# Preparing two attentions inside the stages ahead of them: turned context and weights, and statistics

### What does this kernel compute?

```python
x = x + _L0_attn_ref(_layernorm(x), ...)          # attention, polynomial memory, then the feed-forward "Feed"
x = x + _L0_xattn_ref(_layernorm(x), ctx_512, Wq, Wkv_expand, Wout)   # cross attention, causal, 16 heads
x = x + _L0_ffn_ref(_layernorm(x), wg, w1, v1, w2)                    # routed experts
x = x + _L1_attn_ref(_layernorm(x), W_in, b_in, W_out, b_out, gamma, beta)   # the "mixer"
x = x + _L1_xattn_ref(_layernorm(x), ctx_512, ctx_512)                # grouped attention, 32 query heads, 8 of keys
x = x + _L1_ffn_ref(_layernorm(x), w_gate, w_up, w_down)              # quantised feed-forward
...
def _layernorm(x, axis=-1, eps=1e-05):
    m = jnp.mean(x, axis=axis, keepdims=True)
    v = jnp.var(x, axis=axis, keepdims=True)
    return (x - m) / jnp.sqrt(v + eps)
...
# cross attention
qp = q @ Wq.T
kv = latent_kv @ Wkv_expand.T
k, v = jnp.split(kv, 2, axis=-1)
...
return out @ Wout.T
# grouped attention
scores = jnp.einsum('bkgsd,bktd->bkgst', qh, kh) * scale
attn = jax.nn.softmax(scores, axis=-1)
out = jnp.einsum('bkgst,bktd->bkgsd', attn, vh)
```

### What does the change do?

Cross attention's q and kv weights and the context are turned in Feed: the weights behind the turning of the last group's y, the context behind hidden chunks 1 and 2 of the last group, with ScalarE's copies there. VectorE takes the statistics of twelve tiles in the last group, GpSimd their deviations at the end. Only the output weight is turned in the cross stage, behind the first scores and the second tile's values. The mixer's last two tiles take in the turning of the doubled context in five pieces with two copies, statistics of eight tiles, deviations of two, the keys of the first tile and the norms of two. In grouped attention the deviations of the rest go ahead of the copies into the frame, the first exponential goes ahead of the third norm, and the wait for the frame moves to the first mixing of values. The experts' spread and gate tiles now lie in the area of the turned operands, whose place is kept from Feed to the experts.

```diff
+class CrossTurned:
+
+
+
+    def __init__(self, sc):
+        self.area = sc.sb("x0_area", [P, NT * P + C * D + 2 * D])
+        self.cT = self.area[0:LAT, 0:NT * P].rearrange("p (t k) -> p t k", k=P)
+        self.wqT = self.area[:, NT * P:NT * P + C * D].rearrange("p (c d) -> p c d", d=D)
+        self.wkT = self.area[0:LAT, NT * P + C * D:NT * P + C * D + D]
+        self.wvT = self.area[0:LAT, NT * P + C * D + D:NT * P + C * D + 2 * D]
+        self.mv = sc.sb("x0_mv", [P, NT, 2])
+        self.rstd = sc.sb("x0_rstd", [P, NT])
...
+class GroupedStart:
+
+
+    EARLY = 8
+
+    def __init__(self, sc):
+        self.cst = sc.sb("g1_cst", [P, 3, NT])
+        self.st = sc.sb("g1_st", [P, NT, 6])
+        self.mv = sc.sb("g1_mv", [P, NT, 2])
+        self.rstd = sc.sb("g1_rstd", [P, 2, NT])
+        self.z = sc.sb("g1_z", [P, 2, D])
+        self.kT = sc.sb("g1_kT", [P, NT, P])
+        self.kbd = sc.sb("g1_kbd", [P, 2, 2, KVH, S])
+
+    def constants(self, pool):
+        pool.memset(self.cst[:, 0, :], -0.5)
+        pool.memset(self.cst[:, 1, :], 1e-5)
+        pool.memset(self.cst[:, 2, :], -1.0)
+
+    def deviations(self, pool, some):
+        cst, mv, rstd = self.cst, self.mv, self.rstd
+        power(pool, rstd[:, 0, some], mv[:, some, 1], cst[:, 1, some], cst[:, 0, some])
+        pool.tensor_tensor(rstd[:, 1, some], mv[:, some, 0], cst[:, 2, some], ALU.mult)
+        pool.drain()
+        return pool.tensor_tensor(rstd[:, 1, some], rstd[:, 1, some], rstd[:, 0, some], ALU.mult)
+
+    def norm_tile(self, act, Xt, t):
+        return act.activation(self.z[:, t % 2, :].rearrange("p (g h d) -> p g h d", g=QG, d=GD), Xt[:, t, :].rearrange("p (h g d) -> p g h d", g=QG, d=GD),
+                              ACT.Identity, scale=self.rstd[:, 0, t:t + 1], bias=self.rstd[:, 1, t:t + 1])
+
+    def build_keys(self, pool, K, t):
+        return pool.tensor_tensor(self.kbd[:, t % 2, :, :, :], self.kT[:, t, :].rearrange("p (b k) -> p b k", b=2).unsqueeze(2).broadcast_to([P, 2, KVH, S]),
+                                  K["head8"].unsqueeze(1).unsqueeze(3).broadcast_to([P, 2, KVH, S]), ALU.mult)
...
+                pool.wait_ge(x_stats, once + 1)
+                power(pool, cross.rstd[:, 0:EARLY], cross.mv[:, 0:EARLY, 1], x_cst[:, 1, :], x_cst[:, 0, :]).then_inc(x_rstds, 1)
...
+                def turn_cross_weights():
+                    pe.wait_ge(x1s, NG)
+                    pe.wait_ge(cross_w.here, 48)
+                    wq_ps = ao_ps[:, 0:2, :].rearrange("p j d -> p (j d)")
+                    wkv_ps = ao_ps[0:LAT, 2:4, :].rearrange("p j d -> p (j d)")
+                    for c in range(C):
+                        for o in range(C):
+                            nc.tensor.transpose(wq_ps[:, c * D + o * P:c * D + (o + 1) * P], cross_w.q[:, o, c * P:(c + 1) * P], K["ident"])
+                    for o in range(4):
+                        i = nc.tensor.transpose(wkv_ps[:, o * P:(o + 1) * P], cross_w.kv[:, o, :], K["ident"])
+                    i.then_inc(wturned, 1)
+
+                def turn_context(dst, some):
+                    for n, t in enumerate(some):
+                        i = nc.tensor.transpose(dst[0:LAT, n * P:(n + 1) * P], ctx[:, t, 0, :], K["ident"])
+                    i.then_inc(wturned, 1)
+
                 def feed_hidden(g, more=True):
...
+                        if not more and m == 1:
+                            turn_context(out_ps[:, :, :].rearrange("p k n -> p (k n)"), range(0, NT // 2))
+                        if not more and m == 2:
+                            pe.wait_ge(w_in, turns + WEIGHTS)
+                            turn_context(ao_ps[:, :, :].rearrange("p j d -> p (j d)"), range(NT // 2, NT))
...
                         turn_y(g + 1)
+                        turn_cross_weights()
...
+                        if g == NG - 1 and m == 3:
+                            act.wait_ge(wturned, turns + CTX_LOW)
+                            act.activation(cross.cT[:, 0:NT // 2, :], out_ps[0:LAT, :, :].rearrange("p b (t k) -> p (b t) k", k=P), ACT.Copy).then_inc(w_in, 1)
...
+                    if g == NG - 1:
+                        act.wait_ge(wturned, turns + CTX_HIGH)
+                        act.activation(cross.cT[:, NT // 2:NT, :], ao_ps[0:LAT, :, :].rearrange("p j (t k) -> p (j t) k", k=P), ACT.Copy).then_inc(w_in, 1)
...
+                        act.wait_ge(wturned, turns + WEIGHTS)
+                        act.activation(cross.wqT, ao_ps[:, 0:2, :], ACT.Copy)
+                        act.activation(cross.wkT, ao_ps[0:LAT, 2, :], ACT.Copy)
+                        act.activation(cross.wvT, ao_ps[0:LAT, 3, :], ACT.Copy).then_inc(w_in, 1)
...
+                        if g == NG - 1:
+                            for t in range(2 * m, 2 * m + 2):
+                                dve.bn_stats(x_st[:, t, :], Xt[:, t, :])
+                    if g == NG - 1:
+                        dve.drain()
+                        for t in range(EARLY):
+                            i = dve.bn_aggr(cross.mv[:, t, :], x_st[:, t, :])
+                        i.then_inc(x_stats, 1)
...
-                for n, some in enumerate((slice(0, PT), slice(PT, NT))):
-                    pool.wait_ge(stats, 2 * once + n + 1)
-                    power(pool, rstd[:, some], mv[:, some, 1], cst[:, 1, some], cst[:, 0, some]).then_inc(rstds, 1)
-                    if n == 0:
-                        values_frame(pool, vk, HD).then_inc(framed, 1)
-                        pool.drain()
+                values_frame(pool, vk, HD).then_inc(framed, 1)
+                pool.drain()
+                pool.wait_ge(stats, 2 * once + 2)
+                some = slice(NT - TG, NT)
+                power(pool, rstd[:, some], mv[:, some, 1], cst[:, 1, some], cst[:, 0, some]).then_inc(rstds, 1)
...
-                pe.wait_ge(weights, 48)
-
-                for c in range(C):
-                    for o in range(C):
-                        nc.tensor.transpose(score_ps[:, c, o * P:(o + 1) * P], cross_w.q[:, o, c * P:(c + 1) * P], ident)
-                        nc.tensor.transpose(score_ps[:, c, D + o * P:D + (o + 1) * P], cross_w.out[:, o, c * P:(c + 1) * P], ident)
-                for o in range(4):
-                    i = nc.tensor.transpose(vq_ps[0:LAT, o * P:(o + 1) * P], cross_w.kv[:, o, :], ident)
-                i.then_inc(wturned, 1)
-                ctx_dst = [probT_ps[0:LAT, 0, :], probT_ps[0:LAT, 1, :], out_ps[0:LAT, :], ko_ps[0:LAT, :]]
-                for t in range(NT):
-                    i = nc.tensor.transpose(ctx_dst[t // 4][:, t % 4 * P:(t % 4 + 1) * P], ctx[:, t, 0, :], ident)
-                i.then_inc(ctx_turned, 1)
+
+                def turn_out_weight():
+                    for c in range(C):
+                        for o in range(C):
+                            i = nc.tensor.transpose(probT_ps[:, 0, (c * C + o) * P:(c * C + o + 1) * P], cross_w.out[:, o, c * P:(c + 1) * P], ident)
+                    i.then_inc(wturned, 1)
...
+                make_k(0)
                 turn_z(0)
                 turn_z(1)
+                make_vq(0)
+                make_k(1)
+                score(0)
+                make_vq(1)
+                turn_out_weight()
                 pe.wait_ge(w_in, turns + 1)
-                for t in range(2):
-                    make_k(t)
-                    make_vq(t)
-                score(0)
 
                 for t in range(NT):
...
-                act.wait_ge(wturned, turns + 1)
-                act.activation(wqT[:, :, :], score_ps[:, :, 0:D], ACT.Copy)
-                act.activation(wkT[:, :], vq_ps[0:LAT, 0:D], ACT.Copy)
-                act.activation(wvT[:, :], vq_ps[0:LAT, D:2 * D], ACT.Copy)
-                act.activation(woutT[:, :, :], score_ps[:, :, D:2 * D], ACT.Copy)
-                act.wait_ge(ctx_turned, 1)
-                tokens = lambda a, n: a.rearrange("p (t k) -> p t k", t=n)
-                act.activation(cT[:, 0:8, :], probT_ps[0:LAT, :, :].rearrange("p x (t k) -> p (x t) k", k=P), ACT.Copy)
-                act.activation(cT[:, 8:12, :], tokens(out_ps[0:LAT, :], 4), ACT.Copy)
-                act.activation(cT[:, 12:16, :], tokens(ko_ps[0:LAT, :], 4), ACT.Copy).then_inc(w_in, 1)
...
                 for t in range(2):
                     bring_q(t)
                     bring_v(t)
+                act.wait_ge(wturned, turns + 1)
+                act.activation(woutT[:, :, :], probT_ps[:, 0, :].rearrange("p (c d) -> p c d", d=D), ACT.Copy).then_inc(w_in, 1)
                 exponent(0)
...
-                tile_stats(dve, Xt, st, mv, range(PT)).then_inc(stats, 1)
                 dve.wait_ge(rstds, 2 * once + 1)
 
                 def norm_x(t):
+                    if t == NT - TG:
+                        dve.wait_ge(rstds, 2 * once + 2)
...
                 norm_x(0)
                 norm_x(1)
-                tile_stats(dve, Xt, st, mv, range(PT, NT)).then_inc(stats, 1)
                 build_keys(0)
                 build_keys(1)
```

(140 more changed lines are left out.)

12 lines of the change are left out of this document (1 added, 11 removed).

### What did one profiled run look like?

One profiled execution on the slowest core, in us unless ns is written; L12 is line 12 of the kernel. 1 busy time (PEld: TensorE's weight loads), 2 busy tenths in 40 slices (PEclk: granted clock), 3 DMA queues, 4 the chain that ended last, 5 costly groups with the idle time before them and its releaser, 6 DMA issues. The chain is left out here.

```text
span 1352.9 us, 24670 instructions
## 1 busy us (share of the span) xinstructions
PE 1175.8 (87%) x9336; PEld 751.7 (56%) x9336; DVE 869.0 (64%) x1668; ACT 612.2 (45%) x1122; POOL 490.5 (36%) x479
## 2 busy tenths in 40 slices
PE   4688886999997799989999999999977868988776
PEld 2455554555664567765656656655644536555444
DVE  2688874435432457775768668666666867776884
ACT  2477764444343256652342333323334527566553
POOL 4666661021123100002233333323326762343784
PEclk8699995999999779989999999999998988888897
DMA  4113000000000112425122122122200000000000
GB/s 143 35 32 70 4 1 1 1 0 1 1 1 1 37 36 72 124 67 169 58 73 70 60 74 65 60 68 71 71 16 1 1 1 2 2 2 1 11 22 32
DMA packets 53210, 52.75 MB, mean 39 GB/s; under 512 B 26778, under 2 KB 38884, under 8 KB 53092
## 3 DMA queue, kind: packets, MB, share of 16 engines
q1 hardware_dynamic: 52344, 50.90, 12.6%
q10 hardware_dynamic: 748, 0.26, 0.1%
HBM read 48.79 MB, written 2.36 MB: 38 GB/s over the span
## 5 line engine op out<-in xcount | busy, mean ns | idle before, releaser
L2043 POOL TENSOR_TENSOR moe_h_low<-moe_hid,moe_h_high 128x512 f16<-128x512 f32 x96 | 111.8, 1164 | 256.3 <-ACT moe_h_high L2138 255.9
L2138 ACT ACTIVATE moe_h_high<-moe_hid 128x512 f16<-128x512 f32 x96 | 60.4, 630 | 244.2 <-DVE moe_hid L2178 244.2
L2174 DVE SCALAR_TENSOR_TENSOR moe_tmp<-moe_slot_ps,moe_sg 128x512 f32<-128x512 f32 x96 | 66.0, 687 | 89.1 <-ACT moe_sg L2133 45.4
L2074 PE MATMUL moe_slot_ps<-moe_z_high,w_high 128*128 128x512 f16 x384 | 114.7, 381 | 2.5 <-DVEq L2161 2.2
L2074 PE MATMUL moe_slot_ps<-moe_z_high,w_low 128*128 128x512 f16 x384 | 114.7, 380 | 0.0
L2074 PE MATMUL moe_slot_ps<-moe_z_low,w_high 128*128 128x512 f16 x384 | 114.7, 380 | 0.0
L2083 PE MATMUL moe_out_ps<-w_high,moe_h_high 128*128 128x256 f16 x384 | 104.7, 273 | 1.0 <-POOL moe_h_low L2043 1.0
L2083 PE MATMUL moe_out_ps<-w_low,moe_h_high 128*128 128x256 f16 x384 | 104.7, 273 | 0.0
L2083 PE MATMUL moe_out_ps<-w_high,moe_h_low 128*128 128x256 f16 x384 | 104.7, 273 | 0.0
L566 POOL TENSOR_TENSOR rr<-rr,cst 128x32 f32<-128x32 f32 x16 | 87.2, 5449 | 2.6 <-issue 0.5
L2178 DVE TENSOR_TENSOR moe_hid<-moe_tmp,moe_spread 128x512 f32<-128x512 f32 x96 | 67.2, 700 | 18.3 <-issue 8.8
(11 more groups left out here) (405 smaller groups left out, 3032.9 us busy)
## 6 DMA issues: line engine op xcount, KB each, us to landing
moe_spread<-moe_routes SPq DMA_DIRECT2D x64, 192.0 KB, 2.7
moe_spread<-moe_routes SPq DMA_DIRECT2D x64, 128.0 KB, 2.8
moe_spread<-moe_routes SPq DMA_DIRECT2D x64, 64.0 KB, 2.7
x_up_raw<-in_L_ffn_w_dram SPq DMA_DIRECT2D x16, 192.0 KB, 2.7
x_up_raw<-in_L_ffn_v_dram SPq DMA_DIRECT2D x16, 192.0 KB, 3.3
x_down_raw<-in_L_ffn_w_dram SPq DMA_DIRECT2D x8, 384.0 KB, 3.3
X<-in_x_dram SPq DMA_DIRECT2D x4, 512.0 KB, 9.2
feed_raw<-in_L_attn_mem_w_dram SPq DMA_DIRECT2D x4, 512.0 KB, 6.7
```

The costliest lines, as they stand in the source:

```text
L2043: pool.tensor_tensor(h_low[:, b, :], hid[:, b, :], h_high[:, b, :], ALU.subtract).then_inc(lows, 1)
L2074: i = nc.tensor.matmul(slot_ps[:, b, x, :], ws[:, c, x, chunk_at(n)], zs[:, it % 2, c, :], start=k == 0, stop=k == 3 * C - 1)
L2138: act.activation(h_high[:, n % 2, :], hid[:, n % 2, :], ACT.Copy).then_inc(highs, 1)
L2174: dve.scalar_tensor_tensor(tmp[:, b, :], slot_ps[:, b, 1, :], H_SCALE / W_SCALE, sg[:, b, :], ALU.mult, ALU.mult).then_inc(taken, 1)
```

### How long did it take before?

| | us |
| --- | --- |
| median of 3 executions | 1348.41 (1347.33 to 1348.42) |
| the profiled execution | 1354.73, its span 1352.9 |
| busy in the span: TensorE, VectorE | 1175.8 (87%), 869.0 (64%) |
| busy: ScalarE, GpSimd | 612.2 (45%), 490.5 (36%) |
| mean granted TensorE clock | 0.927 of full speed |

### Faster or slower?

Faster: a run takes 1.3% less time than it did.

The kernel with the change takes 1332.26 us, median of 4 (1327.97 to 1333.33), beside 1348.41 of before (1347.33 to 1351.45, 4): ratio 0.9871, interval 0.9844 to 0.9897, 16 us or 1.2% faster. Run once more it took 1329.51 us beside 1348.82, ratio 0.9856 (0.9833 to 0.9879).

The account below looks back on a forecast made before the run. At two stage borders a serial chain, not busy engines, was taken to bound the time. From 1348.4 us, 4 for cross attention and 11.5 for grouped attention were subtracted, giving 1333 us, range 1328 to 1340.

Parts of the forecast that it names:

- the gain in grouped attention up to the first transpose of probabilities: Start of grouped attention: first transpose of probabilities near 1106.5 instead of 1118.21, 11.5 us earlier.
- The mixer's end: End of the mixer: grows by some 2.5 us, as GpSimd keys, deviations, two norms and second copy run in series.
- a start's gain only carries: Behind both stage borders: each stage keeps its pace after its first tiles, so an earlier first tile carries to the end.
- Net 4 us: Feed and cross attention: 6 us saved at the cross start, about 2.2 us paid in Feed, net gain 4 us.
- The start was to shrink: Cross attention, first weight transpose to first transpose of probabilities: 17.7 us instead of 23.7, 6 saved.
- Feed was to pay 2.2 us: Feed's last group, where TensorE is the pace: sixteen context transposes cost about 2.2 us.
- The rival that stayed away: GpSimd's keys and slower clock set the second round's start, Feed and mixer 5 us longer: 1352 us; chance of slower 0.02.
- The forecast terms: Whole kernel: 4 us net from cross attention and 11.5 us from grouped attention, taken off 1348.4 us.

### Why was the prediction right, and which of its terms were off?

**The cause.** The change is worth 16 us by its medians, 19 in a second measurement, and most of it is the start of grouped attention: from the mixer's first addition to X to the last transpose of probabilities in grouped attention 215.6 us before, 200.0 after, 15.6 less. The larger part of that comes from the order inside grouped attention. With its three moves alone (deviations of fourteen tiles ahead of the frame's copies, first exponential ahead of the third norm, frame waited for at the first mixing) the kernel before fell from 1349.87 to 1340.47 us and this stretch to 203.4 us, 12.2 less. With everything prepared in the mixer and the old order kept it was 210.3, 5.3 less than before; undoing the three moves cost 10.3 us of this stretch. The reason stands in the trace before: ScalarE runs its instructions in order, its third norm waited 10.24 us for deviations that GpSimd computed behind the frame, and the exponentials of scores long ready, with their 1.28 us table load, stood behind it. The three moves ran only together, so what each is worth is not shown. TensorE's wait for the frame, 3.9 us before its third round of scores, went with them.

**Right: the gain in grouped attention up to the first transpose of probabilities.** It was put at 11.5 us earlier (from 1118.2 to near 1106.5, which is 11.7; the sum took 11.5). The trace shows 14.9, of which 3.3 were already there at the mixer's first addition (1029.6 before, 1026.3 after), so 11.6. The closeness is partly luck, as two misses cancel. The mixer's end was to grow by some 2.5 us: from its first addition to grouped attention's first matmul it grew by 1.7 (67.3 to 69.0), as GpSimd's keys and deviations and ScalarE's two norms run (1089.4 to 1094.1) beside the chain that ends in the last addition (1093.78), and only the second copy, to 1094.98, outlasts it. From there to the first transpose of probabilities it took 8.0 us where it had been 21.4, so 13.4 less; the forecast needed 14.

**Missed: that a start's gain only carries.** The prediction said that a stage keeps its pace once its first tiles are through, and that an earlier first tile carries to the end. The loop of grouped attention, from the first to the last transpose of probabilities, itself changed: it took 127.0, 126.4 and 127.3 us in the profiles of the three kernels with the old order, and 122.2 to 123.6 in the five with the new one, 3 to 5 us more gain than forecast. It goes with the granted clock. In the first 65 us of the loop:

| kernel | granted clock | loop, us |
| --- | --- | --- |
| before; with the Feed and cross half alone; with the three moves undone | 0.88, 0.88, 0.87 | 127.0, 126.4, 127.3 |
| after, both profiles; with the three moves alone | 0.96, 0.96, 0.96 | 123.0, 123.0, 123.6 |
| with the mixer and grouped half alone, both profiles | 0.96, 1.00 | 122.7, 122.2 |

Adding the three moves to the kernel before raised that clock and taking them out of the kernel after lowered it, so the order brings it. Between the traces before and after 1.8 of the 4.0 us fall at the loop's head: from the first transpose of probabilities to the fifth reduction of scores on VectorE 8.2 us (1118.21 to 1126.44) and 6.4 (1103.33 to 1109.74). Before, TensorE had been idle for 4.65 us just ahead and then ran at a granted 0.51 for 6 us; after, the clock was back at 1.00 within 1.9 us of the loop's first transpose. The rest lies in the middle, where both kernels have a stretch at the lower level, 1.2 GHz, and the one before stays in it longer. The granted clock of 10 us there, before and after:

```profile
1169.50:1179.50 10.00, 10.00 (x90) 6.35 (x83) 5.24 (x7) 2.90 (x4) 2.59 (x2) 0.54 0.01 2
```

```profile
1153.00:1163.00 10.00, 9.65 (x114) 6.18 (x107) 6.98 (x10) 4.88 (x6) 2.58 (x2) 0.83 0.00 1
```

(Columns: stretch, us, then busy time of TensorE, its weight loads, VectorE, ScalarE, GpSimd, then granted clock, DMA share and GB/s.) At 0.54 two rounds from reduction to reduction took 12.2 us (6.2 and 6.1), at 0.83 10.3 (5.9 and 4.4). Why the lower clock ends sooner with the new order stays open: no run took it apart.

**Right in sum, off in parts: cross attention.** Net 4 us was forecast. With the part of the change in Feed and cross attention alone the kernel was 3.7 us faster (1349.87 to 1346.13), and from Feed's last transpose of y to the end of the cross loop the four profiles of kernels with that part took 190.6 to 191.2 us, the four without it 195.0 to 195.1.

The start was to shrink from 23.7 to 17.7 us and took 18.5, so it gave 5.1 and not 6. What the sum left out is the clock: the second tile's products ran at the lower level (2.07 us for its eight of q), and so ScalarE's copies for that tile and of the output weight reach to 471.4. In the profile of the kernel with the three moves undone, whose code in this stage is the same, the clock was back earlier, these eight took 1.16 us, and the same start took 16.0 us (451.41 to 467.37). TensorE in 10 us of the start after, and in 6.5 us of that kernel's:

```profile
460.00:470.00 10.00, 10.00 (x62) 7.23 (x62) 5.15 (x12) 1.98 (x8) 1.22 (x2) 0.50 0.11 39
```

```profile
459.50:466.00 6.50, 3.77 (x49) 2.62 (x48) 4.64 (x12) 3.05 (x7) 1.21 (x2) 1.00 0.00 0
```

So 2.6 us of this start hang on when the clock comes back, with no edit to its code.

Feed was to pay 2.2 us and paid 2.8. Up to the last hidden chunk the two sets of transposes cost 1.8 us (the last SiLU began 21.6 us after y's last transpose before, 23.4 after); the rest is clock, since the second product ran at 1.2 GHz for 3.4 us before (438.0 to 441.4) and for 5.5 after (440.9 to 446.4). In the second profile of the same kernel that stretch never fell to the lower clock and Feed took 35.2 us, no more than before. The cross loop, for which no change was forecast, gave 1.5 us in the first profile (132.8 to 131.3) and cost 0.7 in the second.

**The rival that stayed away.** A way back to 1352 us was seen in the keys of GpSimd and the slower clock setting the start of the second round, with Feed and mixer 5 us longer. Feed and mixer together grew by 4.5 us at most (2.8 and 1.7). GpSimd's keys of the third tile began at 1106.6 in place of 1115.4, 8.8 us earlier, as its deviations and copies moved forward with everything else. Before, they were ready at 1117.3, 8 us ahead of the scores that use them (1125.3); after, at 1108.5, just as TensorE came to those scores (1108.6). So the keys took nothing back, but there is no slack left either, and the clock gave time instead of taking it.

**The sum.** 1333 was forecast, 1332.3 and 1329.5 were measured. The forecast terms come to 15.5 us; by the stretches of the trace the change is worth 3.8 + 15.6 = 19.4, by medians 16.2 and 19.3. So that the first median meets the forecast within 1 us is partly luck: the loop of grouped attention gave 4.0 us that were in no term, and why the first pair of medians shows 3 us less than the stretches is open. The two profiled executions are even 22.5 us apart; 3.5 of these belong to the end of the program, which is the same code and took 20.5 us in four of the five profiles with the mixer's part of the change and 24.0 in the other and in all three without it. Whether the change makes the short end likelier is open. The profiled execution of before, 1354.73 us, was also slower than each of the four that its median stands on.

**On the table load.** The trace has ScalarE's load of the table for Exp at 1.28 us. At the start of cross attention in the kernel after, the copy ahead of it ended at 471.42, the load began at 471.44 and the exponential at 472.73: the switch cost 1.3 us in all. The Trainium skill, page "ScalarE: Activation LUTs", section "What ACT_TABLE_LOAD costs", gives the same 1283 ns for the load and 1380 ns of draining besides; of that second part this trace shows nothing, and the measurement decides here.

### What carries over to other kernels?

Before work is moved across a stage border, look at what the first in-order wait of each engine there holds up: three moves inside the stage, which free ScalarE of its wait for a third tile's deviations, gave 9.4 us alone, at no cost elsewhere, where the whole change gave 16 to 19. An instruction whose operand comes late belongs behind the instructions whose operands are ready; a table load that those need then starts earlier too. Work put into a busy TensorE stage is not free (0.87 us for eight transposes of 128 columns), so it pays only if it was on the chain at the place it left. And a start's length is not fixed by its instructions alone: one and the same took 16.0 or 18.5 us by the granted clock.

### What did the runs show of the hardware that was not expected?

The end of the program, from the last gate or up product, takes one of two lengths, 24.0 or 20.5 us, with the same instructions. One kernel, with the part of the change in mixer and grouped attention alone, had both. Its timeline first in the profile with 20.5, then in that with 24.0:

```profile
1321.28 1.04 PE L3055 MATMUL q_out_ps<-q_wd,q_hT 128*128 128x256 bf16 x8
1322.15 0.61 PE L3047 MATMUL q_turn_ps<-ident_b,q_quant 128*128 128x128 bf16 x8
```

```profile
1324.99 1.91 PE L3055 MATMUL q_out_ps<-q_wd,q_hT 128*128 128x256 bf16 x8
1326.70 1.06 PE L3047 MATMUL q_turn_ps<-ident_b,q_quant 128*128 128x128 bf16 x8
```

In both TensorE's granted clock falls to 0.50, the 1.2 GHz level, in the same place, 3.5 us behind the last gate or up product; in the first it is back at 1.00 some 7 us later, in the second only 17 us later, 3.5 us from the end (0.90 over 1317 to 1327 in the first, 0.53 over 1320 to 1333 in the second). The Trainium skill, page "TensorE: Matmul & The Clock Gate", section "What's actually happening", says that how many matmuls run at the lower clock varies from run to run of one kernel, and these two profiles bear it out, with 3.5 us between them. The two executions already differed by 3.0 us at Feed's last group (409.5 and 412.5), and both together are nearly all of the 6.4 us between the two spans; the two medians are about as far apart (1331.42 and 1337.57). So differences of a few microseconds are better read from lengths between events of one stage than from medians, and from both directions of an edit, as such lengths vary too: the same code of the feed-forward ahead of cross attention took 35.2 and 37.9 us in two profiles of one kernel.
